# High parts of keys, queries and W1 rounded by ScalarE from the number itself, with no bit masks before the splits

## The diff under test

ScalarE makes the high part from the number itself (its output in fp32r is rounded), and the second part is the number less that high part. The masks of VectorE, their buffers' use and two semaphores go. For W1, GpSimd's subtraction moves from the event "first" to the event "high", behind ScalarE's rounding. The order of SCHEDULE is the same.

```diff
-        w1_raw, w1_high = [part[:, :, :].rearrange("p e n -> p (e n)") for part in (hid, esim)]
+        w1_raw = hid[:, :, :].rearrange("p e n -> p (e n)")
...
# GpSimd
-                elif what == "first":
-                    pool.wait_ge(w1_masked, k + 1)
-                    pool.tensor_tensor(of_expert(w1[:, 1, :], k).bitcast(F32R), of_expert(w1_raw, k), of_expert(w1_high, k), ALU.subtract)                        .then_inc(w1_ready, 1)
+                elif what == "high":
+                    pool.wait_ge(w1_rounded, k + 1)
+                    pool.tensor_tensor(of_expert(w1[:, 1, :], k).bitcast(F32R), of_expert(w1_raw, k), of_expert(w1[:, 0, :], k), ALU.subtract)\
+                        .then_inc(w1_ready, 1)
...
# ScalarE
-                act.wait_ge(*leading_ready[s].at(item, 1))
-                nc.scalar.activation(parts[:, s, 0, 0:cols].bitcast(F32R), rope_b[s][:, 0:cols], ACT.Copy).then_inc(leading_rounded[s].sem, 1)
+                act.wait_ge(*qk_ready[s].at(item, 1))
+                nc.scalar.activation(parts[:, s, 0, 0:cols].bitcast(F32R), rope_a[s][:, 0:cols], ACT.Copy).then_inc(leading_rounded[s].sem, 1)
...
                 elif what == "high":
-                    act.wait_ge(w1_masked, k + 1)
-                    nc.scalar.activation(of_expert(w1[:, 0, :], k).bitcast(F32R), of_expert(w1_high, k), ACT.Copy).then_inc(w1_rounded, 1)
+                    act.wait_ge(w1_scaled, k + 1)
+                    nc.scalar.activation(of_expert(w1[:, 0, :], k).bitcast(F32R), of_expert(w1_raw, k), ACT.Copy).then_inc(w1_rounded, 1)
...
# VectorE
-            def first_weights(e):
-
-                whole, high = of_expert(w1_raw, e), of_expert(w1_high, e)
-                dve.wait_ge(w1_scaled, e + 1)
-                V_.tensor_scalar(high.bitcast(I32), whole.bitcast(I32), high_bits[:, 0:1], None, ALU.bitwise_and).then_inc(w1_masked, 1)
...
             def split(item, s):
                 cols = (QUERIES[item], T)[s]
-                dve.wait_ge(*qk_ready[s].at(item, 1))
-                V_.tensor_scalar(rope_b[s][:, 0:cols].bitcast(I32), rope_a[s][:, 0:cols].bitcast(I32), high_bits[:, 0:1], None, ALU.bitwise_and)\
-                    .then_inc(leading_ready[s].sem, 1)
-                dve.wait_ge(*leading_ready[s].at(item, 1))
-                V_.tensor_tensor(parts[:, s, 1, 0:cols].bitcast(F32R), rope_a[s][:, 0:cols], rope_b[s][:, 0:cols], ALU.subtract)\
+                dve.wait_ge(*leading_rounded[s].at(item, 1))
+                V_.tensor_tensor(parts[:, s, 1, 0:cols].bitcast(F32R), rope_a[s][:, 0:cols], parts[:, s, 0, 0:cols], ALU.subtract)\
                     .then_inc(parts_ready[s].sem, 1)
```

More of the change, by code:

```diff
@@ L469, in program @@
         parts_ready = [signal(f"parts_ready{s}", 1) for s in "qk"]
-        leading_ready = [signal(f"leading_ready{s}", 1) for s in "qk"]
         leading_rounded = [signal(f"leading_rounded{s}", 1) for s in "qk"]
@@ L494, in program @@
         w1_scaled = sem("w1_scaled")
-        w1_masked = sem("w1_masked")
         w1_ready = sem("w1_ready")
@@ L1675, in run @@
                     gate_weights()
-                elif what == "first":
-                    first_weights(k)
                 elif k == "OWN":
```

## The computation

```python
x = x + 0.5 * ffn(layernorm(x), *weights)      # attention, then a mixture of experts
x = x + attn(layernorm(x))                     # softmax of cosine similarities, 512 x 512
x = x + 0.5 * ffn(layernorm(x), *weights)

def ffn(x, ...):                               # x: 4 x 512 x 128, float32
    x = x + mla_attention(rmsnorm(x, w1), ...) # 16 heads of 8, keys and values from a latent of 64, rope, causal
    h = relu(einsum('btd,ehd->bteh', rmsnorm(x, w2), W1) + b1)   # 4 experts, 512 hidden each
    y = einsum('bteh,edh->bted', h, W2) + b2
    return x + (the y of the expert with the largest gate value)
```

## The kernel as it stood

| what | before |
|---|---|
| median of 3 runs | 213.55 us (213.45 to 213.64) |
| profiled execution | 213.86 us, span of the slowest core 212.1 us |
| spans of the 8 cores | 206.6 to 212.1 us |
| mean granted clock of the cores | 0.952 (core 0, the slowest) to 0.984 |
| granted clock of core 0, 40 to 46, 46 to 52, 52 to 58 us | 0.68, 0.50, 0.78 |
| busy, core 0 | PE 178.0, DVE 118.3, ACT 92.0, POOL 54.5 us |
| chain that ended last | PE 44%, DVE 28%, issue 12%, ACT 11%, POOL 2% |

### One profiled run, no edit

One profiled execution on the slowest core, in us unless ns is written; L12 is line 12 of the kernel. 1 busy time (PEld: TensorE's weight loads), 2 busy tenths in 40 slices (PEclk: granted clock), 3 DMA queues, 4 the chain that ended last, 5 costly groups with the idle time before them and its releaser, 6 DMA issues.

```text
span 212.1 us, 3848 instructions; the slowest of 8 cores (206.6 to 212.1 us)
## 1 busy us (share of the span) xinstructions
PE 178.0 (84%) x1360; PEld 118.1 (56%) x1372; DVE 118.3 (56%) x467; ACT 92.0 (43%) x173; POOL 54.5 (26%) x127
## 2 busy tenths in 40 slices
PE   2799899579888888888999997789897979677994
PEld 1543466224343445568989965644543745445993
DVE  4459498897839443352383146376598594345110
ACT  2350734400414789745455626213544436512452
POOL 7660007800313315600201031023000536420000
PEclk9999999955799999999999999999999699999799
DMA  2569000000000000000000000000000000000000
GB/s 61 121 172 310 18 3 2 0 0 5 0 0 0 3 0 2 3 0 3 0 5 0 0 3 0 0 0 0 3 0 3 0 3 0 3 0 0 0 3 25
DMA packets 3770, 3.97 MB, mean 19 GB/s; under 512 B 1572, under 2 KB 3240, under 8 KB 3496
## 3 DMA queue, kind: packets, MB, share of 16 engines
q1 hardware_dynamic: 3752, 3.74, 6.6%
HBM read 3.60 MB, written 0.13 MB: 18 GB/s over the span
## 4 chain that ended last, share of the span: by engine, by line
PE 44%; DVE 28%; issue 12%; ACT 11%; POOL 2%; DMA 2%; DVEq 0%; ACTq 0%; POOLq 0%
DVE score L1476 11%; PE score L1263 8%; ACT pT L811 6%; PE work L1203 6%; PE work L1068 4%; PE work L964 2%; PE score L1226 2%; PE score L1245 2%; PE score L1203 2%; PE work L946 2%; DVE row_max L1476 2%; PE work L948 2%; DMA x_rows<-in_x 2%; PE work L947 2%; PE work L1028 2%
## 5 line engine op out<-in xcount | busy, mean ns | idle before, releaser
L811 ACT ACTIVATE pT<-score 128x768 f32<-128x768 f32 (+2 forms) x40 | 30.1, 813 | 30.8 <-PE score L1245 30.8
L1476 DVE CUSTOM_DVE_ANT_0 score<-score,mask_q 128x128 f32<-128x128 f32 (+3 forms) x64 | 29.2, 521 | 5.0 <-PE score L1226 5.0
L1263 PE MATMUL score<-w,hid 128*128 128x128 f32 x192 | 31.2, 287 | 0.3 <-ACT hid L904 0.2
L1263 PEld LDWEIGHTS score<-w,hid 128*128 128x128 f32 x192 | 26.2, 197 | 1.3 <-ACT hid L904 1.1
L904 ACT ACTIVATE hid<-work,b 128x256 f32<-128x256 f32 x38 | 17.9, 475 | 18.5 <-PE work L948 18.4
L1203 PE MATMUL work<-mask_q,ident_b 128*128 128x512 bf16 x77 | 23.0, 439 | 0.6 <-issue 0.4
L1226 PE MATMUL score<-ks,qs 32*128 32x256 f32 (+3 forms) x96 | 16.7, 432 | 6.0 <-DVE row_max L1476 3.3
L676 POOL TENSOR_SCALAR_AFFINE_SELECT pT<-pT 128x256 f32<-128x256 f32 x32 | 12.2, 416 | 28.4 <-ACT pT L811 28.4
L1476 DVE CUSTOM_DVE_ANT_0 score<-score,own_mask 128x512 f32<-128x512 f32 (+1 forms) x32 | 16.9, 589 | 4.1 <-PE score L1226 4.0
L1068 PE MATMUL work<-pT,v 128*32 128x256 f32 (+3 forms) x320 | 17.4, 341 | 1.2 <-DVE pT L1503 1.0
L696 POOL TENSOR_TENSOR pT<-pT,own_keep 128x128 int32<-128x128 int32 (+1 forms) x21 | 11.0, 553 | 26.7 <-ACT pT L811 26.6
(11 more groups left out here) (252 smaller groups left out, 308.3 us busy)
## 6 DMA issues: line engine op xcount, KB each, us to landing
hid<-in_W1T SPq DMA_DIRECT2D x1, 1024.0 KB
w<-in_W2T SPq DMA_DIRECT2D x1, 1024.0 KB, 10.5
x_rows<-in_x SPq DMA_DIRECT2D x1, 256.0 KB, 3.3
cos<-in_cos SPq DMA_DIRECT2D x1, 256.0 KB, 3.9
turned_sin<-in_sin SPq DMA_DIRECT2D x2, 128.0 KB, 3.9
own_cos<-in_own_cos SPq DMA_DIRECT2D x1, 128.0 KB, 9.6
own_turned_sin<-in_own_sin SPq DMA_DIRECT2D x2, 64.0 KB, 9.0
pick_own<-in_pick_own SPq DMA_DIRECT2D x1, 128.0 KB, 7.8
```

The costliest lines, as they stand in the source:

```text
L811: nc.scalar.activation(dst, src, ACT.Exp, scale=SCALE).then_inc(sc_free[i].sem, 1)
L1263: last = pe.matmul(accum_y[:, t * P:(t + 1) * P], hid[:, c % 4, t * P:(t + 1) * P], w2[:, c, :], start=False, stop=(c == NCH - 1 and t == ...
L1476: ins = V_.tensor_tensor_reduce(SC[i][:, j, to:to + cols], SC[i][:, j, to:to + cols], masks[:, T - cols:T], 1.0, LOWEST, ALU.add, ALU.max, ...
```

## A guess before measuring

The prediction took a chain of waits over VectorE, GpSimd and ScalarE as the bound, with TensorE following. It summed 213.55 - 0.7 + 0.2, and a little more for a shorter half-clock stretch, to 212.9 us, between 210.9 and 214.0.

## On the chip

Change in run time: +2.8%.

The changed kernel takes 219.56 us (median of 4 runs, 218.0 to 219.93) against 213.50 us: a ratio of 1.0282 (95% interval 1.0252 to 1.0312), so it is slower by some 6 us. In its profiled execution core 0 spans 217.8 us and the other cores 211.5 to 212.6 us. Ratios and intervals leave out the executions in which one die ran slower at a lower clock; the medians include them.

A forecast was written before the change was run, and what follows sets the result against it.

The forecast's parts named there:

- has idle time: GpSimd's W1 subtractions move behind ScalarE's rounding, first at 73.6 us, where GpSimd was said to be idle; no cost was given.
- The second mask of W1: On VectorE near 40 us: took 1.87 us instead of some 0.48 while GpSimd was busy, and held the next maxima.
- a shorter stretch at half clock: Core 0's stretch at half granted clock becomes shorter, for a little more gain, with no separate size.
- a fall in another stretch: Shifted TensorE idle time drops the clock elsewhere or keeps it low longer, with whole split losses: 214.3 us; slower 0.18.
- The gain near 40 us: With the second mask gone and TensorE's products earlier, the maxima start near 39.6 to 39.8 instead of 40.37: about 0.7 us.
- The losses at the splits: Keys and queries: ScalarE's rounding now precedes the subtraction, losing 0.27 us in the first pass, about 0.15 and 0.05 in the second.
- The masks near 57 and 82 us: These removed VectorE masks lie beside TensorE's filler products or in idle time, and bring nothing.

## Afterwards

### Why the prediction was wrong

The forecast was 212.9 us (210.9 to 214.0); 219.56 was measured.

- **Cause of the outcome.** The change puts GpSimd's subtractions of W1 behind ScalarE's rounding, on core 0 into 73.8 to 77.5 and 91.2 to 92.5 us. There they hold two VectorE operations of 8 elements, from 0.17 to 1.19 and 1.03 us, that TensorE waits for. TensorE's granted clock falls to 0.5 (1.2 GHz) behind the first on all eight cores, and behind the second on three. With the third and the fourth subtraction made to wait until VectorE had passed those places, and nothing else different from the changed kernel, the time was 213.82 us (ratio to the kernel before 1.0015, interval 0.9992 to 1.0038): the whole loss is back, but for at most 0.8 us. With the third alone out of the way it was 216.58 us, and with the subtractions moved in the kernel before and nothing else changed, 217.98.
- **The step that failed** was that the subtractions move to where GpSimd "has idle time", so that the sum had no term for the move. GpSimd was idle there, but VectorE was not: it came with two operands from SBUF. In the changed kernel's trace the 8-element subtraction of the maxima (L1481, two SBUF operands) ends 0.03 us after the W1 subtraction beside it, and so does the comparison of the expert choice (L1550, 0.02 us). The reduction of the maxima (L1466) and the shift of the queries (L1502), which read PSUM and one SBUF operand, took 0.70 and 0.42 us beside the same subtractions as without them, and the reduction of the logits (L1548), with one input, 0.16. That the number of SBUF operands decides is read from these rows; no run changed it by itself.
- The Trainium skill states this rule on the page "SBUF — State Buffer", section "Who interferes with whom": a VectorE instruction with two SBUF inputs contends with a GpSimd instruction that reads SBUF, and the pair of ports that they share is an exclusive lock. This trace agrees: a 0.17 us operation took 1.19 us and ended with the subtraction that it met.
- **A clue stood in the trace before.** The second mask of W1 took 1.87 us instead of 0.48 while GpSimd was busy. The prediction read it as a cost of the old place, and did not ask whom the subtraction would meet at the new one. That mask reads one tensor and a column of constants, so what held it need not be the same. A nearer clue is the same split of the maxima one turn earlier, beside GpSimd's selects (core 0 of the kernel before), where its two operations took 0.41 and 0.33 us in place of 0.17:

```profile
73.08 1.49 POOL L676 TENSOR_SCALAR_AFFINE_SELECT pT<-pT 128x256 f32<-128x256 f32 x4 [3.39 <-ACT pT L811]
...
73.46 0.41 DVE L1489 TENSOR_TENSOR max_parts<-row_max,high_bits 128x8 int32<-128x8 int32 x1
...
73.91 0.33 DVE L1491 TENSOR_TENSOR max_parts<-row_max,max_parts 128x8 f32<-128x8 f32 x1
```

- **The clock was left out on the wrong side.** The forecast counted on a shorter stretch at half clock, and named a fall in another stretch only as the way to end slower, at 214.3 us, with no wait that would set it off. The early stretch did get shorter on core 0 (40 to 46, 46 to 52, 52 to 58 us: 0.68, 0.50, 0.78 before, 0.86, 0.57, 0.72 after), but four cores of the kernel before were already back at full clock by 52 us, and seven of the changed one; no run shows time won by it. The fall behind the first hold cost more. On core 0 the hold itself turned a lead of 0.75 us into 0.30 late, 1.05 us, and the stretch at half clock behind it made that 2.21, another 1.91 us. With 8 more fillers on TensorE in that wait, VectorE held as long as before (1.22 us), the clock stayed at 1.00 and the time was 216.12 us, 3.4 us less than the changed kernel. So most of the first hold's cost is the clock, not the wait.
- **The gain near 40 us was right.** Counted from the keys' rope sum, which starts at 17.59 before and 17.83 after, the maxima's part of the chain begins 22.78 us later before (40.37) and 22.13 after (39.96): 0.65 us against 0.7 forecast. By the timeline, which shows the first of the maxima before at 40.29, it is 0.57.
- **The losses at the splits were oversized.** From the start of the same sum to the end of the keys' subtraction it is 5.13 us before (22.72) and 5.22 after (23.05) in the first block, 1.94 and 2.08 in the second: 0.09 and 0.14 us, against 0.27 and 0.15. The copies of the values started sooner too, since the queries' rounding did. With the split changed alone the kernel took 214.23 us (ratio 1.0015, 0.998 to 1.0049).
- **The masks near 57 and 82 us** were said to bring nothing, and no run shows that they did.
- **Open:** why the 0.65 us gained at 40 us does not show in the time once the holds are gone. The slowest core still ends near 212 us (212.1 in the kernel before, 212.0 in the profile of the kernel with both subtractions out of the way), with its clock at half in the early stretch and, with both out of the way, again between 139 and 144 us, as in six cores of that profile. Nor was it shown how the holds go with falls of the clock as late as 127 to 149 us, though 2.4 of core 0's 5.7 us in the profile after are lost between 128 and 152 us. With only the third subtraction out of the way four of eight cores fell there, two of them to a granted clock of 0.77 over the stretch and two to 0.92; with both, six fell, all to 0.92; and in the kernel before, with no hold, core 3 fell there too (0.84). Nor is it known why a hold is not always followed by a fall: with the subtractions moved in the kernel before and nothing else changed, two of eight cores were held for 1.19 and 1.22 us and kept their clock at 1.00 up to 100 us.

### What to carry to other kernels

When an instruction is moved on GpSimd, look at what VectorE does at the new place, and above all at short operations with two SBUF operands that another engine waits for: a row that lasts several times its usual length and ends together with a GpSimd row is the sign. A wait that puts the GpSimd work behind such an operation can be had for nothing where its result is needed later: with two such waits this kernel was back at 213.82 us. Where TensorE lives on filler products, a new wait of a microsecond is to be priced with the clock that may fall behind it, on the slowest of all cores.

### What the runs showed that was not expected

- A wait of 1.72 us, where it had been 0.67, was followed by half clock on core 0, behind a stretch in which TensorE had been busy 2.28 of 4 us (2.79 before); on the seven other cores waits of 1.73 to 1.76 us were followed by it too. It is no certain sign: with only the place of the subtractions changed, two cores with waits of 1.76 and 1.78 us kept their clock there.
- One fall between 127 and 149 us (granted clock 0.77 against 1.00 over the stretch) made 213.5 - 210.0 = 3.5 us of difference between two cores of one execution, of the changed kernel with 8 more fillers, that were level at 124.3 us. The time is that of the slowest core, so a fall that meets one core in eight is paid whole: in the profile after, core 0, alone with a granted clock below 1.00 in that stretch (0.84), is 1.7 to 2.9 us behind the others ahead of it and 5.2 to 6.3 us at the end.
